# A two-layer gated transformer stack on eight cores: fp8 rounding divided between ScalarE and VectorE, and the last expert's output and the second layer norm done tile by tile

## The chip, the cores and the metric

The kernel runs on the 8 cores of one Trainium2 chip. Each core holds 4 of the 32 sequences, that is 256 tokens of 256 features, and computes the whole stack for them; the cores exchange nothing. The metric is the device time of one launch, that of the slowest core, in microseconds (us).

## The reference

The stack has four residual blocks, each behind a layer norm without weights, and each scaled by the tanh of a gate:

```
x = x + tanh(g_xattn[0]) * L0_xattn(layernorm(x), ctx)   # 16 heads of 16, 4 key heads, RMS norms, rotary, causal
x = x + tanh(g_ffn[0])   * L0_ffn(layernorm(x))          # 8 experts of width 256, top 2, gelu(gate) * up, down
x = x + tanh(g_xattn[1]) * L1_xattn(layernorm(x), ctx)   # 16 latent heads, weights folded into one query and one output matrix
x = x + tanh(g_ffn[1])   * L1_ffn(layernorm(x))          # gate, up, down of 256 x 768, weights rounded to fp8
```

In the last block every weight matrix is first rounded to float8 (e4m3, three mantissa bits) and read back as fp32: `wq = w.astype(float8_e4m3fn).astype(x.dtype)`. A value beyond the largest float8 number becomes NaN there. The kernel does this rounding with fp32 arithmetic on the chip, and each weight matrix (gate, up, down) is 128 x 1536 in the on-chip memory.

## The kernel before

The 256 tokens are two tiles of 128 (t = 0, 1). The program of each engine is written out by hand, one list of instructions for each, and the engines meet at semaphores alone; so an instruction that waits holds up everything behind it on its own engine. SP issues all loads, in the order of use, and one store at the end (L406) once both result tiles are there. PE is TensorE, DVE is VectorE, ACT is ScalarE, POOL is GpSimd.

**First layer.** Attention, then a layer norm and a router, then the loop over eight experts. In pass e TensorE does the gate and up products of expert e+1 (`up`), in three passes of high and low halves, in some passes one weight fold of the next layer (`fold_m`), and then the down of expert e (`down`). ScalarE applies Gelu, makes the high half of a later expert's weights, and evicts folds. GpSimd makes the low half (`low`). VectorE multiplies gate by up (`product_e`) and adds each expert's result to x, weighted by the router (`mix`). `down(e)` signals s_dn once, behind the matmuls of both tiles; its two tiles lie side by side in one bank of PSUM.

**Second layer.** VectorE takes bn_stats (`spread`) and their aggregates (`statistics`) and subtracts the mean into y; TensorE transposes y (`transpose_y`), ScalarE and VectorE write the high and low half of the transposed y. The folds `fold_m(7)` and `fold_out(8)` stand ahead of the transposes on TensorE. Then come the queries, the scores, a softmax in four quarters (tile t, half j), for which GpSimd does two of the shifts and two of the multiplications by the reciprocal sum, the context, and the output projection `project1`, tile by tile. VectorE adds the projected tile to x (`residual1`), and the last layer norm follows. TensorE runs 16 matmuls on zeros behind project1 (`keep_busy`, L1117) and 3 more behind the transposes. The last block has six gate/up groups (f = 0 to 5), each with Silu on ScalarE, a product and a split into halves, and then the down; the result is scaled, x is added (tile 0 on GpSimd at L491, tile 1 on VectorE at L803), and stored.

**The rounding.** A matrix is rounded in three pieces of 128x512; nine pieces in all. A piece needs six steps: two that make from the exponent of each weight the unit to which it is to be rounded (`fp8_unit`), and four that add and subtract this unit and carry overflow to NaN (`fp8_round`). All six are on VectorE for the first two pieces of the gate matrix (`gate_step`). For the six pieces of up and down, VectorE makes the units (`unit_step`) and GpSimd does the four rounding steps; for the third piece of gate as well. VectorE's steps stand between its products and mixes in passes 1 to 5, behind the second layer norm, and behind the first softmax maximum. GpSimd's stand behind its low halves and the rotary keys, and go on until the last layer norm; two shifts and two multiplications of the softmax lie between them. The gate/up matmuls of the last block wait for s_q8 >= 6, and from the third piece on for s_q8 >= 7.

Of the kernel before, what the change touches and what calls it, by code (L numbers as in the profile page):

```python
# [14 lines left out]
I32 = mybir.dt.int32  # L15
# [8 lines left out]
P = 128  # L24
# [17 lines left out]
OVERFLOW = 3.4028234663852886e38 / 464.0  # L42

RING = 4
GATE_STEPS = 14
WARM = 12, 4, 16, 3
# [88 lines left out]


def fp8_unit(vector, step, w, unit):

    if step == 0:
        return vector.tensor_scalar(unit.bitcast(I32), w.bitcast(I32), 0x7F800000, None, ALU.bitwise_and)  # L140
    return vector.tensor_scalar(unit, unit, 2.0 ** -6, 1.5 * 2.0 ** 20, ALU.max, ALU.mult)


def fp8_round(eng, step, q, w, unit, t):

    if step == 0:
        return eng.tensor_tensor(t, w, unit, ALU.add)
    if step == 1:
        return eng.tensor_tensor(t, t, unit, ALU.subtract)
    if step == 2:  # L150
        return eng.tensor_scalar(unit, t, OVERFLOW, 0.0, ALU.mult, ALU.mult)
    return eng.tensor_tensor(q, t, unit, ALU.add)
# [20 lines left out]
def build(nc, a, out, sb, sb_twice, sem, bank):  # L173
# [71 lines left out]
    unit, rounded = scratch[:, 0:FW // 3], scratch[:, FW // 3:2 * FW // 3]  # L245


    FP = FW // 3
    free = [v.rearrange(r) for v, r in ((probs[:, 0], "p h k -> p (h k)"), (krep[:], "p t g b n d -> p (t g b n d)"),
                                        (cqs[:], "p j n -> p (j n)"), (a1T, "p q n -> p (q n)"))]  # L250
    *punit, prounded = (v[:, i * FP:(i + 1) * FP] for v in free for i in range(v.shape[1] // FP))
# [34 lines left out]
    ps_d = [bank[4 + i][:].rearrange("p (t n) -> p t n", t=NT) for i in range(2)]  # L286
# [31 lines left out]
    s_kv, s_q8 = sem("kv_roped"), sem("fp8_ready_pool")  # L318
    s_exponent, s_unit, s_fp8 = sem("fp8_exponent"), sem("fp8_unit_for_pool"), sem("fp8_step")
# [36 lines left out]
    def normalise(engine, queue, t, j):  # L356

        hs = slice(H // 2 * j, H // 2 * (j + 1))
        queue.wait_ge(s_rec1[t][j], 1)
        engine.tensor_tensor(probs[:, t, hs], probs[:, t, hs], bc(rec[:, t, hs], 2, S), ALU.mult).then_inc(s_pr1[t][j], 1)  # L360

    with nc.Block() as block:

        @block.sync
        def _(sp):
# [40 lines left out]
            sp.dma_start(out.rearrange("t p c -> p t c"), oy[:]).then_inc(s_out, 16)  # L406
            sp.wait_ge(s_out, 16)

        @block.gpsimd
        def _(pool):  # L410
# [59 lines left out]
            for j in (1, 2):  # L470
                for i in range(3):
                    piece = slice(i * FP, (i + 1) * FP)
                    n = 3 * (j - 1) + i
                    pool.wait_ge(s_unit, n + 1)
                    for step in range(4):
                        chain(fp8_round(G, step, ffw[:, j, piece], ffr[:, j, piece], punit[n], prounded))
                        if n == 3 and step == 2:
                            shift1(G, pool, 1, 0)
                            normalise(G, pool, 0, 0)
                            shift1(G, pool, 1, 1)  # L480
                            normalise(G, pool, 1, 0)
                    pool.sem_inc(s_q8, 1)

            piece = slice(2 * FP, 3 * FP)
            pool.wait_ge(s_fp8, GATE_STEPS)
            for step in range(4):
                chain(fp8_round(G, step, ffw[:, 0, piece], ffr[:, 0, piece], unit, prounded))
            pool.sem_inc(s_q8, 1)
# [5 lines left out]
        def _(dve):  # L494
# [3 lines left out]
            def spread(t):  # L498
                V.bn_stats(bn[:, t], x[:, t]).then_inc(s_bn, 1)
# [100 lines left out]
            def gate_step(k):  # L600

                i, step = divmod(k, 6)
                w, q = (v[:, 0, i * FP:(i + 1) * FP] for v in (ffr, ffw))
                if k == 0:
                    dve.wait_ge(s_ff[0], 16)
                else:
                    dve.wait_ge(s_fp8, k)
                if step < 2:
                    fp8_unit(V, step, w, unit).then_inc(s_fp8, 1)
                else:  # L610
                    fp8_round(V, step - 2, q, w, unit, rounded).then_inc(s_fp8, 1)

            def unit_step(k):

                n, step = divmod(k, 2)
                j, i = 1 + n // 3, n % 3
                if step == 0:
                    dve.wait_ge(s_ff[j], 16)
                    fp8_unit(V, 0, ffr[:, j, i * FP:(i + 1) * FP], punit[n]).then_inc(s_exponent, 1)
                else:  # L620
                    dve.wait_ge(s_exponent, n + 1)
                    fp8_unit(V, 1, ffr[:, j, i * FP:(i + 1) * FP], punit[n]).then_inc(s_unit, 1)
# [61 lines left out]
            def mix(e):  # L684
                dve.wait_ge(s_dn, e + 1)
                if e:
                    dve.wait_ge(s_mix, NT * e)
                for t in range(NT):
                    V.scalar_tensor_tensor(x[:, t], ps_d[e % 2][:, t], comb[:, t, e:e + 1], x[:, t],  # L689
                                           ALU.mult, ALU.add).then_inc(s_mix, 1)  # L690
# [4 lines left out]
            for e in range(NE):  # L695
                if e + 1 < NE:
                    product_e(e + 1, 0)
                    if 1 <= e <= 5:
                        gate_step(2 * e - 2)
                    product_e(e + 1, 1)  # L700
                    if 1 <= e <= 5:
                        unit_step(2 * e - 2)
                mix(e)
                if 1 <= e <= 5:
                    gate_step(2 * e - 1)
                    unit_step(2 * e - 1)
                if e in FOLD_AT:
                    fold(FOLD_AT[e])
# [15 lines left out]
            for k in (10, 11):  # L724
                gate_step(k)
                unit_step(k)
# [29 lines left out]
            dve.wait_ge(s_q8, 2)  # L756
            maximum1(0, 0)
            shift1(V, dve, 0, 0)
            for k in range(12, GATE_STEPS):
                gate_step(k)  # L760
# [12 lines left out]
            context_low(1)  # L773
            residual1(0)
            residual1(1)
# [7 lines left out]
            y_low(2, 1)  # L783

# [21 lines left out]
        def _(act):  # L806
# [118 lines left out]
            fold(8)  # L925

# [29 lines left out]

            queries(3)
            act.wait_ge(s_r3, 1)
# [14 lines left out]
            context_high(1)  # L973
            load_table(3, ACT.Silu)

# [21 lines left out]
        def _(pe):  # L997
# [176 lines left out]
            def down(e):  # L1174
                pe.wait_ge(s_ew[1][e % RING], 16 * (e // RING + 1))
                w = raw[:, e % RING, EPARTS[1]].rearrange("p (f n) -> p f n", f=2)
                pe.wait_ge(s_ac, 2 * (e + 1))
                if e >= 2:
                    pe.wait_ge(s_mix, NT * (e - 1))
                for t in range(NT):  # L1180
                    for f in range(2):
                        last = mm(ps_d[e % 2][:, t], act_[:, e % 2, f, t * P:(t + 1) * P], w[:, f], start=(f == 0), stop=(f == 1))  # L1182
                last.then_inc(s_dn, 1)
# [12 lines left out]
            fold_out(8)  # L1196
            transpose_y(1, 0)
            transpose_y(1, 1)

# [73 lines left out]
            for f in range(FT):  # L1273
                if (CT - 1) * FI + (f + 1) * P > 2 * FP:
                    pe.wait_ge(s_q8, 7)
                if f >= NGU:
                    pe.wait_ge(s_fac, f - NGU + 1)
                for j, yy in enumerate((yhi, ylo)):
                    if f == 0:
                        pe.wait_ge((s_yh, s_yl)[j], 3 * NT)  # L1280
                    for k, w in ((0, wg), (1, wu)):
                        for c in range(CT):
                            last = mm(ps_gu[f % NGU][k], w[:, c * FI + f * P:c * FI + (f + 1) * P], yy[:, c],  # L1283
                                      start=(j + c == 0), stop=(j == 1 and c == CT - 1))
                last.then_inc(s_fgu, 1)
# [133 lines left out]
```

## Time and profile before

| | before |
|---|---|
| median of 3 runs | 135.54 us (135.46 to 136.42) |
| the profiled execution | 135.59 us |
| its span on the slowest core (core 3) | 133.8 us |
| spans of the 8 cores | 130.6 to 133.8 us |
| TensorE matmuls busy | 119.3 us, 89% |
| VectorE busy | 96.8 us, 72% |
| GpSimd busy | 74.2 us, 55% |
| ScalarE busy | 54.2 us, 40% |

The span runs from the first to the last instruction of the core; the time of the run is 1.8 us longer. Shares of busy time are means over stages with different limits. An instruction's duration includes the time in which it has started and is held up by another engine. The chain of waits follows the work that ended last back from the end; "issue" is time for which the profile shows no cause.

### The profile page before, as it was taken

The page shows a single profiled execution, that of the slowest core. Times are in us where ns is not written, and L with a number is a line of the kernel's source. Part 1 is how long each engine was busy: PE and PEld are TensorE (multiplying, and loading weights), DVE is VectorE, ACT ScalarE, POOL GpSimd, SP SyncE. Part 2 cuts the span into 40 slices and gives each one's busy share as a digit, 9 for nine tenths or more (in the row PEclk, how much of TensorE's full clock was granted, in tenths as well). Part 3 has the DMA queues.
Part 4 walks back from the last instruction along what each step waited for, and adds up shares of the span by engine and source line. Part 5 has one row for each costly group of instructions (what it writes and reads, how often), then busy time and mean ns, then how long its engine had stood idle before and what let it go on. Part 6 is the DMA issues. An engine that isn't in the chain of part 4 may idle for free.

```text
span 133.8 us, 2315 instructions; the slowest of 8 cores (130.6 to 133.8 us)
## 1 busy us (share of the span) xinstructions
PE 119.3 (89%) x863; PEld 99.0 (74%) x863; DVE 96.8 (72%) x225; ACT 54.2 (40%) x104; POOL 74.2 (55%) x77
## 2 busy tenths in 40 slices
PE   6849999999899999999999959699997999669980
PEld 2247768797599999999999939399944597249970
DVE  0759396436976356998999995887899953971862
ACT  3156266165548154254212140342696750023830
POOL 4649000043526999446999998950189998910001
PEclk9985699999999999999999999999999999967997
DMA  4999999999999681870989200000000000000002
GB/s 124 189 336 293 331 333 344 313 331 327 345 348 323 233 222 38 209 216 22 256 239 311 64 0 0 2 5 0 0 0 5 0 0 0 0 0 0 5 0 78
DMA packets 4891, 19.54 MB, mean 146 GB/s; under 512 B 528, under 2 KB 1168, under 8 KB 4240
## 3 DMA queue, kind: packets, MB, share of 16 engines
q1 hardware_dynamic: 4880, 19.40, 48.0%
q8 instruction: 7, 0.11, 0.3%
q14 instruction: 4, 0.03, 0.1%
HBM read 19.13 MB, written 0.26 MB: 145 GB/s over the span
## 4 chain that ended last, share of the span: by engine, by line
PE 70%; DVE 19%; DMA 5%; issue 3%; ACT 1%; SPq 1%
PE bank L1171 17%; PE bank L1182 11%; DMA early_inputs<-in_early 5%; PE bank L1283 5%; PE bank L1207 5%; PE bank L1235 4%; PE bank L1094 4%; PE bank L1036 3%; PE bank L1004 2%; PE bank L1117 2%; PE bank L1228 2%; PE bank L1289 2%; PE bank L1018 2%; DVE prob_sum L739 2%; DVE probs L360 2%
## 5 line engine op out<-in xcount | busy, mean ns | idle before, releaser
L444 POOL TENSOR_TENSOR expert_lo<-expert_raw,expert_hi 128x512 fp32r<-128x512 f32 x16 | 21.3, 1357 | 28.0 <-ACT expert_hi L867 20.2
L1182 PE MATMUL bank<-expert_raw,layer_weights 128*128 128x256 f32 x64 | 15.4, 383 | 1.6 <-issue 1.6
L1171 PE MATMUL bank<-yT_hi,expert_hi 128*128 128x256 f32 x64 | 14.1, 302 | 0.0
L1182 PEld LDWEIGHTS bank<-expert_raw,layer_weights 128*128 128x128 f32 x64 | 11.6, 190 | 3.3 <-issue 2.0
L1117 PE MATMUL bank<-zeros_bf 128*128 128x512 bf16 x35 | 11.9, 505 | 1.3 <-POOL zeros_bf L413 1.3
L1171 PE MATMUL bank<-yT_hi,expert_lo 128*128 128x256 f32 x64 | 12.8, 281 | 0.0
L1171 PE MATMUL bank<-yT_lo,expert_hi 128*128 128x256 f32 x64 | 12.7, 280 | 0.0
L867 ACT ACTIVATE expert_hi<-expert_raw 128x1024 fp32r<-128x1024 f32 x8 | 8.5, 1058 | 8.8 <-DMA expert_raw<-in_experts 8.8
L907 ACT ACTIVATE q_cos_sin<-bank 128x256 f32<-128x256 f32 x16 | 6.0, 380 | 13.4 <-PE bank L1171 13.4
L1171 PEld LDWEIGHTS bank<-yT_hi,expert_hi 128*128 128x128 f32 x64 | 10.2, 189 | 0.3
L1171 PEld LDWEIGHTS bank<-yT_lo,expert_hi 128*128 128x128 f32 x64 | 9.8, 188 | 0.0
L1171 PEld LDWEIGHTS bank<-yT_hi,expert_lo 128*128 128x128 f32 x64 | 9.8, 188 | 0.0
L689 DVE SCALAR_TENSOR_TENSOR x_res<-bank,comb,x_res 128x256 f32<-128x256 f32 x16 | 7.0, 474 | 3.8 <-PE bank L1182 3.8
L815 ACT ACTIVATE yT_hi<-bank 128x256 fp32r<-128x256 f32 x6 | 2.2, 384 | 17.5 <-PE bank L1111 17.5
L1117 PEld LDWEIGHTS bank<-zeros_bf 128*128 128x128 bf16 x35 | 4.2, 125 | 6.7 <-issue 3.6
L682 DVE TENSOR_TENSOR layer_weights<-q_cos_sin,bank 128x256 f32<-128x256 f32 x16 | 6.4, 409 | 3.6 <-ACT q_cos_sin L907 3.6
L491 POOL TENSOR_TENSOR y<-y,x_res 128x256 f32<-128x256 f32 x1 | 0.7, 721 | 12.5 <-DVE y L801 12.5
L1094 PEld LDWEIGHTS bank<-a1T_a,layer_weights 128*128 128x128 f32 x64 | 7.6, 192 | 0.1
L1094 PE MATMUL bank<-a1T_a,layer_weights 128*128 128x64 f32 x64 | 7.6, 271 | 0.0
L1235 PE MATMUL bank<-layer_folded 128*128 128x256 f32 x48 | 6.3, 291 | 0.0
L1235 PEld LDWEIGHTS bank<-layer_folded 128*128 128x128 f32 x48 | 5.9, 192 | 0.5 <-issue 0.5
L354 POOL TENSOR_TENSOR probs<-probs,score_max 128x512 f32<-128x512 f32 x2 | 2.1, 1044 | 7.4 <-ACT probs L954 7.4
(188 smaller groups left out, 299.3 us busy)
## 6 DMA issues: line engine op xcount, KB each, us to landing
expert_raw<-in_experts SPq DMA_DIRECT2D x8, 512.0 KB, 11.2
layer_weights<-in_layer SPq DMA_DIRECT2D x2, 1536.0 KB, 14.1
layer_weights<-in_layer SPq DMA_DIRECT2D x1, 2560.0 KB, 12.4
ffn_raw<-in_ffn SPq DMA_DIRECT2D x3, 768.0 KB, 20.1
layer_weights<-in_layer SPq DMA_DIRECT2D x2, 1024.0 KB, 18.4
expert_raw<-in_experts SPq DMA_DIRECT2D x8, 256.0 KB, 9.1
next_inputs<-in_next SPq DMA_DIRECT2D x1, 528.0 KB, 12.5
kv_in<-in_kv SPq DMA_DIRECT2D x1, 512.0 KB, 22.8
```

The lines of the kernel that those rows point to most:

```text
L444: G.tensor_tensor(wlo[:, e % RING, cols], raw[:, e % RING, cols], whi[:, e % RING, cols].bitcast(FP32), ALU.subtract).then_inc(s_wl, 1)
L682: V.tensor_tensor(act_[:, e % 2, f], gl[:, f], ps_u[e % 2][f], ALU.mult).then_inc(s_ac, 1)
L689: V.scalar_tensor_tensor(x[:, t], ps_d[e % 2][:, t], comb[:, t, e:e + 1], x[:, t], ALU.mult, ALU.add).then_inc(s_mix, 1)
L867: A.activation(whi[:, e % RING], raw[:, e % RING, EPARTS[0]], ACT.Copy).then_inc(s_wh, 1)
L907: A.activation(gl[:, f], ps_g[e % 2][f], ACT.Gelu).then_inc(s_gl, 1)
L1094: last = mm(ps_fold[i][:, n * DCTX:(n + 1) * DCTX], wq[:, h, c * P:(c + 1) * P], a2[:, h // 2, (h % 2) * DCTX:(h % 2 + 1) * DCTX], start=T ...
L1117: mm(bank[bank_i][:], zeros[:, 0:P], zeros[:], start=True, stop=True)
L1171: last = mm(dst, ww[:, c, o:o + P], yy[:, c], start=(j + c == 0), stop=(j == 2 and c == CT - 1))
L1182: last = mm(ps_d[e % 2][:, t], act_[:, e % 2, f, t * P:(t + 1) * P], w[:, f], start=(f == 0), stop=(f == 1))
L1207: last = mm(ps_qt[i][:, (q % 2) * TOK:(q % 2 + 1) * TOK], w[:, c, q * P:(q + 1) * P], yy[:, c], start=(j + c == 0), stop=(j == 2 and c == ...
L1235: last = mm(ps_y1[t], cc[:, t, q], w[:, q], start=(j + q == 0), stop=(j == 2 and q == NP - 1))
L1283: last = mm(ps_gu[f % NGU][k], w[:, c * FI + f * P:c * FI + (f + 1) * P], yy[:, c], start=(j + c == 0), stop=(j == 1 and c == CT - 1))
```

## The change

Rounding takes five instructions a piece and leaves GpSimd. ScalarE makes c = |w| * (2^20 - 2^10) with an Abs activation (`spread_`); VectorE takes max(c, least) - w (`excess`) and max(c, least) minus that (`rounded`), which leaves the rounded weight; ScalarE multiplies it by a large constant, by which too large values overflow (`overflow`); VectorE adds zero times that product (`fp8`). Pieces are numbered 0 to 8 over gate, up and down, and alternate between two pairs of buffers. Pieces 0 to 5 are done in passes 1 to 6 of the expert loop, piece 6 behind the second layer norm, pieces 7 and 8 between the context and the last block. GpSimd keeps the low halves, the rotary keys, its four softmax instructions and the last add.

The last expert's down signals each tile, and its second tile gets another bank of PSUM; VectorE runs mix, bn_stats, aggregate and y for tile 0, and then for tile 1. `fold_out(8)` goes behind the two transposes. The first warming group has 15 matmuls, not 16. Each result tile is stored by a DMA of its own.

```diff
-GATE_STEPS = 14
-WARM = 12, 4, 16, 3
+PIECES = 9
+WARM = 12, 4, 15, 3
...
-    ps_d = [bank[4 + i][:].rearrange("p (t n) -> p t n", t=NT) for i in range(2)]
+    ps_d = [[bank[4 + e % 2][:, t * C:(t + 1) * C] if e < NE - 1 or t == 0 else bank[0][:, 0:C] for t in range(NT)] for e in range(NE)]
...
                 sp.wait_ge(s_res[t], 1)
-            sp.dma_start(out.rearrange("t p c -> p t c"), oy[:]).then_inc(s_out, 16)
-            sp.wait_ge(s_out, 16)
+                sp.dma_start(out[t], oy[:, t]).then_inc(s_out, 16)
+            sp.wait_ge(s_out, 16 * NT)
...
-            for j in (1, 2):
-                for i in range(3):
...
-                    for step in range(4):
-                        chain(fp8_round(G, step, ffw[:, j, piece], ffr[:, j, piece], punit[n], prounded))
...
+            shift1(G, pool, 1, 0)
+            normalise(G, pool, 0, 0)
+            shift1(G, pool, 1, 1)
+            normalise(G, pool, 1, 0)
...
+            def excess(n):
+
+                dve.wait_ge(s_fc, n + 1)
+                V.scalar_tensor_tensor(f8t[n % 2], f8c[n % 2], F8_LEAST, ffn_piece(ffr, n), ALU.max, ALU.subtract).then_inc(s_fs, 1)
+
+            def rounded(n):
+
+                dve.wait_ge(s_fs, n + 1)
+                V.scalar_tensor_tensor(f8t[n % 2], f8c[n % 2], F8_LEAST, f8t[n % 2], ALU.max, ALU.subtract).then_inc(s_ft, 1)
+
+            def fp8(n):
+
+                dve.wait_ge(s_fz, n + 1)
+                V.scalar_tensor_tensor(ffn_piece(ffw, n), f8c[n % 2], 0.0, f8t[n % 2], ALU.mult, ALU.add).then_inc(s_q8, 1)
...
+            for e in range(NE - 1):
+                product_e(e + 1, 0)
+                if e:
+                    excess(e - 1)
+                product_e(e + 1, 1)
+                if e:
+                    rounded(e - 1)
                 mix(e)
+                if e:
+                    fp8(e - 1)
                 if e in FOLD_AT:
                     fold(FOLD_AT[e])
...
-            dve.wait_ge(s_mix, NT * NE)
-            spread(0)
-            spread(1)
-            statistics(2)
             for t in range(NT):
+                dve.wait_ge(s_dn, NE + t)
+                mix(NE - 1, (t,))
+                dve.wait_ge(s_mix, NT * (NE - 1) + t + 1)
+                spread(t)
+                dve.wait_ge(s_bn, NT * 2 + t + 1)
+                chain(V.bn_aggr(mv[:, t], bn[:, t]))
                 V.tensor_scalar(y[:, t], x[:, t], mv[:, t, 0:1], None, ALU.subtract).then_inc(s_yn, 1)
...
             dve.sem_inc(s_r3, 1)
+            excess(6)
+            rounded(6)
+            fp8(6)
...
-            dve.wait_ge(s_q8, 2)
             maximum1(0, 0)
             shift1(V, dve, 0, 0)
-            for k in range(12, GATE_STEPS):
-                gate_step(k)
...
             context_low(1)
+            for n in (7, 8):
+                excess(n)
+                rounded(n)
             residual1(0)
+            fp8(7)
             residual1(1)
...
             y_low(2, 1)
+            fp8(8)
...
+            def spread_(n):
+
+                act.wait_ge(s_ff[n // 3], 16)
+                if n >= 2:
+                    act.wait_ge(s_q8, n - 1)
+                A.activation(f8c[n % 2], ffn_piece(ffr, n), ACT.Abs, scale=F8_SPREAD).then_inc(s_fc, 1)
+
+            def overflow(n):
+
+                act.wait_ge(s_ft, n + 1)
+                A.activation(f8c[n % 2], f8t[n % 2], ACT.Copy, scale=OVERFLOW).then_inc(s_fz, 1)
...
                     gelu(e + 1)
+                if e < 6:
+                    spread_(e)
                 if e + RING < NE:
                     weights_high(e + RING)
                 if e in FOLD_AT:
                     fold(FOLD_AT[e])
+                if 1 <= e < NE - 1:
+                    overflow(e - 1)
...
             fold(8)
+            spread_(6)
...
+            overflow(6)
             queries(3)
+            spread_(7)
             act.wait_ge(s_r3, 1)
             exps1(0, 0)
...
             context_high(1)
+            spread_(8)
+            overflow(7)
             load_table(3, ACT.Silu)
+            overflow(8)
...
-                last.then_inc(s_dn, 1)
+                    if t or e == NE - 1:
+                        last.then_inc(s_dn, 1)
...
             fold_m(7)
-            fold_out(8)
             transpose_y(1, 0)
             transpose_y(1, 1)
+            fold_out(8)
...
-                if (CT - 1) * FI + (f + 1) * P > 2 * FP:
-                    pe.wait_ge(s_q8, 7)
...
             for f in range(FT - 1):
+                pe.wait_ge(s_q8, 8 if (f + 1) * C <= 2 * FP else PIECES)
                 pe.wait_ge(s_fal, f + 1)
```

## Rows read from the trace of the kernel before

**Rows 1.** Chain of waits, last experts to first queries: start us, us, what.

```profile
72.07 1.78 PE bank L1182 x8
...
78.42 1.65 issue
80.07 1.98 PE bank L1182 x8
...
82.07 0.89 DVE x_res L689 x2
...
83.77 0.26 DVE mean_var L505 x2
...
84.05 1.64 DVE y L717 x2
...
86.74 4.49 PE bank L1207 x36
```

**Rows 2.** Timeline there, VectorE and TensorE: start, us, engine, line, out<-in.

```profile
77.23 1.48 DVE L141 TENSOR_SCALAR cos_sin_qw<-cos_sin_qw 128x512 f32<-128x512 f32 x1
...
79.23 0.73 DVE L682 TENSOR_TENSOR layer_weights<-q_cos_sin,bank 128x256 f32<-128x256 f32 x2
...
83.69 1.08 PE L1104 MATMUL bank<-layer_weights 128*64 128x256 f32 x8
```

**Rows 3.** Chain of waits: the first layer norm, then the last one to the end.

```profile
31.98 0.44 DVE bn_stats L499
...
34.26 0.73 DVE y L515 x2
...
112.97 0.44 DVE bn_stats L499
...
114.54 1.12 DVE rsqrt_steps L117
...
117.92 0.42 DVE y L515
...
119.51 1.28 PE bank L1117 x3
120.79 6.18 PE bank L1283 x48
126.97 2.64 PE bank L1289 x22
```

**Rows 4.** Timeline of GpSimd beside the last layer norm, one of five instructions.

```profile
114.35 1.27 POOL L149 TENSOR_TENSOR a1T_a<-a1T_a,q_blockdiag 128x512 f32<-128x512 f32 x1
```

**Rows 5.** Busy time by stretch: its length; PE, PEld, DVE, ACT, POOL (count); clock, DMA.

```profile
48.50:70.30 21.80, 21.80 (x163) 20.97 (x162) 20.18 (x33) 7.12 (x13) 16.25 (x16) 1.00 0.65 161
...
118.40:120.80 2.40, 2.40 (x9) 1.67 (x9) 1.11 (x3) 0.77 (x2) 0.00 (x0) 0.50 0.00 0
120.80:129.60 8.80, 8.80 (x72) 8.80 (x71) 4.99 (x12) 4.80 (x12) 0.00 (x0) 0.95 0.01 2
```

**Rows 6.** Timeline, single instructions of 128x512 on VectorE and ScalarE.

```profile
56.24 0.68 DVE L147 TENSOR_TENSOR q_blockdiag<-ffn_raw,q_blockdiag 128x512 f32<-128x512 f32 x1
...
90.23 0.42 DVE L140 TENSOR_SCALAR a1T_a<-ffn_raw 128x512 int32<-128x512 int32 x1
...
93.89 0.60 ACT L929 ACTIVATE k_blockdiag<-bank 128x512 f32<-128x512 f32 x1 [2.04 <-PE bank L1207]
```

**Rows 7.** Timeline of VectorE: the two last residuals, with the idle time before.

```profile
109.57 0.48 DVE L753 SCALAR_TENSOR_TENSOR x_res<-bank,tanh_gates,x_res 128x256 f32<-128x256 f32 x1 [1.51 <-PE bank L1235]
...
112.45 0.48 DVE L753 SCALAR_TENSOR_TENSOR x_res<-bank,tanh_gates,x_res 128x256 f32<-128x256 f32 x1 [1.93 <-PE bank L1235]
```

**Rows 8.** Timeline of TensorE: the warming matmuls behind project1.

```profile
112.25 3.63 PE L1117 MATMUL bank<-zeros_bf 128*128 128x512 bf16 x16
```

**Rows 9.** Timelines of ScalarE and SP: one of four table loads, the store.

```profile
107.31 1.28 ACT L811 ACT_TABLE_LOAD   x1
...
131.23 0.40 SPq L406 DMA_DIRECT2D out<-y  x1
```

More of the change, by code:

```diff
@@ L134, in split_passes @@
     return ((w[0], y[0]), (w[1], y[0]), (w[0], y[1]))
[L137 to L152, printed above, removed]
 def stack_kernel(nc, a, out):
@@ L244, in build @@
     scratch = qbd[:].rearrange("p t g n -> p (t g n)")
-    unit, rounded = scratch[:, 0:FW // 3], scratch[:, FW // 3:2 * FW // 3]
     FP = FW // 3
-    free = [v.rearrange(r) for v, r in ((probs[:, 0], "p h k -> p (h k)"), (krep[:], "p t g b n d -> p (t g b n d)"),
-                                        (cqs[:], "p j n -> p (j n)"), (a1T, "p q n -> p (q n)"))]
-    *punit, prounded = (v[:, i * FP:(i + 1) * FP] for v in free for i in range(v.shape[1] // FP))
+    spare = krep[:].rearrange("p t g b n d -> p (t g b n d)")
+    f8c, f8t = ([v[:, k * FP:(k + 1) * FP] for v in (scratch, spare)] for k in range(2))
     heads, headsT = (krep[:, j].rearrange("p g b n d -> p (g b n d)") for j in range(2))
@@ L468, in _ @@
                     pool.wait_ge(s_kv, 2 * i + h2 + 1)
-            for j in (1, 2):
-                for i in range(3):
-                    piece = slice(i * FP, (i + 1) * FP)
-                    n = 3 * (j - 1) + i
-                    pool.wait_ge(s_unit, n + 1)
-                    for step in range(4):
-                        chain(fp8_round(G, step, ffw[:, j, piece], ffr[:, j, piece], punit[n], prounded))
[L477 to L488, printed above, removed]
+            shift1(G, pool, 1, 0)
+            normalise(G, pool, 0, 0)
+            shift1(G, pool, 1, 1)
+            normalise(G, pool, 1, 0)
             pool.wait_ge(s_scaled, 1)
@@ L598, in fold @@
                 V.tensor_tensor(lo, fold_view(i), hi.bitcast(FP32), ALU.subtract).then_inc(s_fd, 1)
[L600 to L622, printed above, removed]
+            def excess(n):
[7 more added lines that the diff above has]
+                V.scalar_tensor_tensor(ffn_piece(ffw, n), f8c[n % 2], 0.0, f8t[n % 2], ALU.mult, ALU.add).then_inc(s_q8, 1)
             for t, j in ((0, 0), (0, 1), (1, 0)):
@@ L682, in product_e, with mix @@
                 V.tensor_tensor(act_[:, e % 2, f], gl[:, f], ps_u[e % 2][f], ALU.mult).then_inc(s_ac, 1)
-            def mix(e):
+            def mix(e, tiles=range(NT)):
                 dve.wait_ge(s_dn, e + 1)
@@ L687, in mix @@
                     dve.wait_ge(s_mix, NT * e)
-                for t in range(NT):
-                    V.scalar_tensor_tensor(x[:, t], ps_d[e % 2][:, t], comb[:, t, e:e + 1], x[:, t],
+                for t in tiles:
+                    V.scalar_tensor_tensor(x[:, t], ps_d[e][t], comb[:, t, e:e + 1], x[:, t],
                                            ALU.mult, ALU.add).then_inc(s_mix, 1)
@@ L1181, in down @@
                     for f in range(2):
-                        last = mm(ps_d[e % 2][:, t], act_[:, e % 2, f, t * P:(t + 1) * P], w[:, f], start=(f == 0), stop=(f == 1))
-                last.then_inc(s_dn, 1)
+                        last = mm(ps_d[e][t], act_[:, e % 2, f, t * P:(t + 1) * P], w[:, f], start=(f == 0), stop=(f == 1))
+                    if t or e == NE - 1:
+                        last.then_inc(s_dn, 1)
             up(0)
```

21 lines of the change are left out of this document (5 added, 16 removed).

## The prediction

> **What bounds the kernel now.** The profiled execution took 135.59 us, 0.05 above the median of 135.54; its slowest core spans 133.8. The sum below goes against 135.59, so 1.8 us around the span stay as they are. I read the chain of waits first, and asked of each stage which engine ends last. Through the experts TensorE runs without a gap up to 78.4 us; there stands the only hole of that stage, 1.65 us, ahead of the last expert's down, and behind it comes a long VectorE stretch before the second layer's queries start at 86.74 [rows 1]. The timeline of VectorE gives the hole its cause: two rounding steps (the first 1.48 us) and a fold run ahead of the last two products, which end at 79.96, while the work of TensorE before it had ended at 78.42 [rows 1, 2].
>
> The second place is the last layer norm. From the start of its last bn_stats to the start of the first y it takes 4.95 us (112.97 to 117.92); the same steps in the first layer norm of this execution, with one more small instruction, take 2.28 (31.98 to 34.26) [rows 1, 3]. Instructions of 128x2 elements last 1.12 us there because VectorE and GpSimd block one another: the instruction that starts at 114.54 ends when GpSimd's rounding step, 114.35 to 115.62, ends [rows 3, 4]. TensorE meanwhile has run out of its 16 warming matmuls, and its granted clock falls to 0.50 (the 1.2 GHz level) for 118.4 to 120.8; the stretch behind it has 0.95 [rows 5]. These two places, and not the 72% that VectorE is busy, are what the change can win from.
>
> **The prices.** A piece of 128x512 weights needs three scalar_tensor_tensor instructions on VectorE and two activations on ScalarE. No row shows the first with both tensors in SBUF: the nearest is the tensor_tensor of the same size with GpSimd idle, 0.68 [rows 6]. I take 0.68. Upper end: twice the 128x256 scalar_tensor_tensor of the residual, 2 x 0.48 = 0.96 [rows 7]. Lower end: the one-tensor step of the same size, 0.42 [rows 6]. An activation of 128x512 costs 0.60 [rows 6]; all nine pieces make 27 x 0.68 = 18.4 on VectorE and 18 x 0.60 = 10.8 on ScalarE.
>
> **Pieces 0 to 5, in the expert loop: nothing.** TensorE sets the pace there. VectorE was 20.18 of 21.80 us busy from 48.5 to 70.3 with the old steps in it, and TensorE still had no gap in that stretch [rows 5]. Each product has the whole next gate/up pass of TensorE as its cover. ScalarE was busy 7.12 of 21.80 and gets some 4 x 1.2 = 4.8 more. Without the cover a pass would lose what its product is late.
>
> **The hole at 78.42: minus 1.65.** Expert 5's down ends at 73.85 [rows 1]. Behind it VectorE now has two mixes (0.89), one rounding step (0.68), a fold (0.68), a product (0.37), one more step (0.68) and the last product (0.37): 77.5, and that product's Gelu is ready by then. That is 0.9 before 78.42, so the last down starts there. What is late next is VectorE.
>
> **Tile by tile: the queries start 2.4 earlier in all.** VectorE mixes expert 6 from 78.45 to 79.35, runs fp8(5) to 80.0 and mixes tile 0 of the last expert, whose four matmuls are done by 79.4. Mix 0.47, bn_stats 0.44, aggregate 0.13 (half of 0.26 [rows 1]) and y 0.42, with a wait of 0.03 between them: y of tile 0 at 81.55, of tile 1 some 1.5 later, 83.05. The 0.42 is the y of the last layer norm, run with GpSimd idle [rows 3]; here both took 1.64, as GpSimd was rounding [rows 1]. It rounds no more, so each is 0.42. TensorE does fold 7 till about 82, transposes tile 0, waits for tile 1 (83.05 to 83.3), and then does fold 8, which is moved behind the transposes and takes 1.08 [rows 2]: queries at 84.38 against 86.74, minus 2.36. Fold 8 costs some 0.4 of that, as ScalarE's high half would let the queries start at 83.95.
>
> **Piece 6 and the softmax: plus 0.1, between 0 and 0.6.** fp8(6) waits for an overflow that stands behind the third eviction of queries on ScalarE, and the first maximum stands behind fp8(6) on VectorE; but the next maximum waits for scores from TensorE anyway. spread_(7) puts 0.60 ahead of the first exponentials on ScalarE [rows 6]; the sum that reads them has about 0.5 of that covered by the maximum in front of it. Here the Trainium skill's page "ScalarE: Activation LUTs", section "Rules for kernel authors", speaks against the change: it puts multiplications and the like on VectorE, which by its figure for bf16 is up to about 3 times as fast per element. The rows for fp32 say 0.60 against 0.42. By three times 0.42 (an estimate) this step would be 1.26, and the total 0.7 longer, 129.9.
>
> **Pieces 7 and 8 ahead of the residual: nothing, up to plus 1.4.** VectorE idled 1.51 and 1.93 before the two residuals, 3.44 in all [rows 7]. Five new steps go there, 5 x 0.68 = 3.4: just covered. At 0.96 each they take 4.8 and the layer norm is 1.4 late. Below 0.68 nothing is won, since project1 on TensorE ends last. fp8(8) goes behind y_low, where the first product waits over 2 us for Silu.
>
> **The last layer norm: minus 2.67.** GpSimd has nothing left but the last add, so 4.95 becomes 2.28. The first y ends at 118.34 - 2.36 + 0.1 - 2.67 = 113.4.
>
> **TensorE behind it: minus 1.5 more.** project1 ended at 112.4, just before the residual of 112.45 [rows 7], and now ends at 110.15; 15 warming matmuls at 3.63 / 16 = 0.227 each [rows 8] last until 113.5: the transposes wait 0.1 for them, and there is no idle time for the clock to fall in. Transposes to 114.0, three warming matmuls at 0.227 in place of 1.28 [rows 3]: the gate/up matmuls start at 114.7 instead of 120.79, minus 6.1 altogether. The stretch of 8.8 us behind it then runs at 1.00 instead of 0.95 [rows 5]: 8.8 x 0.05 = 0.44. The down's 2.64 stays [rows 3].
>
> **The store: plus 0.1, between minus 0.4 and plus 0.4.** Tile 0's issue, 0.40 on SP [rows 9], starts when GpSimd's add ends; tile 1's comes behind it, a little later than the one issue now, with half the bytes. One length of an issue either way bounds it.
>
> Sum: -6.1 - 0.44 + 0.1 = -6.4, so 135.59 - 6.4 = **129.2 us**.
>
> **Rivals.** *The rounding is not covered in the second layer.* Five steps (3.4) count in full, and fp8(6) too (0.68): 129.2 + 4.1 = 133.3. For it: the cover is as long as the work to 0.04. Against it: TensorE's project1 ends last there in the old chain, and only excess over the cover counts.
>
> *Port contention makes VectorE the bound in the loop: slower.* GpSimd still does the low halves and the kv tables there, 16.25 of the 21.80 us [rows 5]. Twelve of the new steps fall in the four passes of this stretch; each could wait for a whole GpSimd instruction of 1.27 [rows 4], 1.95 in place of 0.68. With 7.9 for eight products (0.37), four pairs of mixes (0.89) and two folds (0.68) VectorE then needs 12 x 1.95 + 7.9 = 31.3 in 21.8: TensorE loses 9.5, and the time is 138.7. It decides against the change once a step takes 1.8 on average (a loss of 7.8). The skill's "GPSIMD Engine Reference", section "8. Key points", has it that GpSimd shares its SBUF interfaces with VectorE, with contention for instructions of two SBUF inputs, which is just what the new steps are; the trace agrees with its 1.12 for 128x2. Against it: the old steps suffered the same (1.48 in place of 0.42) and held TensorE nowhere but at the end, and GpSimd's own lows are early.
>
> *Abs brings table loads.* No row has an Abs. Were it in none of the loaded tables, each spread_ would cost two loads of 1.28 [rows 9]; the one before the exponentials alone makes 129.2 + 2.6 = 131.8, and 18 loads on ScalarE, 23 us, would also delay Gelus: 132 to 137. Against it: Copy runs between Gelu and Exp with no load. The same page, section "Table sets: the hidden batching unit", lists abs as a filler of every set.
>
> *The clock falls all the same.* Then 1.1 + 0.44 are not won: 130.7. Against it: no gap of TensorE is left there.
>
> **How the numbers follow.** A measurement can tell about 1%, 1.36 us, from no change: faster is below 134.2, slower above 136.9. Forecast, with the lost clock and the step prices within their bounds, 0.73; uncovered rounding 0.18; contention 0.05; table loads 0.04. Of the uncovered case 0.02 lies above 134.2, of contention 0.01 below 136.9, and table loads split into 0.02, 0.01 and 0.01. So faster 0.73 + 0.16 + 0.02 = 0.91, same 0.02 + 0.01 + 0.01 = 0.04, slower 0.05. Upper end of the range: 129.2 + 1.4 + 0.5 + 1.5 = 132.6, with 0.96 per step, the worse softmax and the lost clock; half of the uncovered case lies below it. Lower end: the store 0.4 better, fold 8 hidden (0.4) and the softmax's blocked multiplications freed (up to 1): 127.5.
>
> **What would show it.** Right: no gap before the last down; y of the second norm at 0.42 each; GpSimd empty behind the softmax; the last norm at about 2.3 from bn_stats to y; granted clock 1.00 up to the last downs. Wrong: a gap of TensorE before an earlier down (contention), table loads beyond four, residuals that start long after project1 ends, or steps of far more than 0.68.

## The result

The time went from 135.54 us (136.64 in the median of ten runs taken beside the new kernel) to 129.45 us, the median of ten runs (129.18 to 140.81). The ratio is 0.951, with a 95% interval of 0.946 to 0.955. In some executions of an eight-core program one half of the chip runs at a lower clock; the medians hold such runs and the ratios leave them out. The profiled execution took 129.68 us, 5.91 less than the 135.59 of before. Its span on the slowest core (core 3 again) is 127.46 us instead of 133.81, and 2.22 us lie around it instead of 1.78.

The page of the new kernel, busy time by engine (us, share of the span, instructions):

```profile
PE 117.3 (92%) x862; PEld 97.4 (76%) x862; DVE 90.5 (71%) x226; ACT 64.0 (50%) x122; POOL 42.8 (34%) x49
```

GpSimd lost 31 us of work, ScalarE got 10 more. VectorE is busy for 6 us less with 226 instructions in place of 225, though its new steps are longer than the old ones; experiment 1 shows why.

The chain of waits of the new kernel, last experts to the end (start us, us, what); it answers to [rows 1, 3]:

```profile
77.53 1.74 PE bank L1165 x8
79.27 0.03 issue
...
83.34 0.36 DVE y L676
...
85.20 4.45 PE bank L1191 x36
...
98.46 1.49 POOL probs L339
...
104.74 5.75 PE bank L1219 x48
110.48 3.25 PE bank L1100 x15
113.73 0.73 PE bank L1094 x4
114.46 0.65 PE bank L1100 x3
115.11 5.84 PE bank L1265 x48
120.95 2.64 PE bank L1271 x22
```

Where the old chain had 1.65 of "issue" ahead of the last down, it now has 0.03. From project1 (L1219) on it is TensorE alone: the last layer norm has left the chain, because the 15 warming matmuls (L1100) end later than its first y, if only by 0.1.

Busy time by stretch (length; PE, PEld, DVE, ACT, POOL with counts; clock, DMA share, GB/s), against [rows 5]:

```profile
48.50:70.30 21.80, 21.80 (x162) 20.97 (x161) 18.98 (x30) 12.42 (x23) 17.82 (x16) 1.00 0.48 155
114.20:120.60 6.40, 6.40 (x52) 5.88 (x52) 4.34 (x11) 4.06 (x11) 0.00 (x0) 1.00 0.01 3
```

In the expert loop TensorE still has no gap, and VectorE has more idle time than before (18.98 busy against 20.18). In the last block the granted clock is 1.00 from the first matmul; before it was 0.50, then 0.95.

VectorE's timeline (start, us, line, operation, out<-in, idle before): two steps in the loop, one ahead of the last down, a y of the second norm, the last softmax multiplication, and the last norm from the second residual on:

```profile
50.89 1.43 DVE L576 SCALAR_TENSOR_TENSOR q_blockdiag<-q_blockdiag 128x512 f32<-128x512 f32 x1
...
53.69 1.57 DVE L581 SCALAR_TENSOR_TENSOR ffn_w<-q_blockdiag 128x512 fp32r<-128x512 f32 x1
...
75.52 0.68 DVE L581 SCALAR_TENSOR_TENSOR ffn_w<-q_blockdiag 128x512 fp32r<-128x512 f32 x1
...
81.88 0.35 DVE L676 TENSOR_SCALAR y<-x_res,mean_var 128x256 f32<-128x256 f32 x1
...
99.91 0.69 DVE L339 TENSOR_TENSOR probs<-probs,sum_recip 128x512 f32<-128x512 f32 x1
...
110.52 0.48 DVE L712 SCALAR_TENSOR_TENSOR x_res<-bank,tanh_gates,x_res 128x256 f32<-128x256 f32 x1 [0.32 <-PE bank L1219]
111.04 0.43 DVE L467 BATCH_NORM_STATS2 bn_stats<-x_res 128x6 f32<-128x256 f32 x1
...
112.19 0.16 DVE L118 TENSOR_TENSOR rsqrt_steps<-variances,rstd 128x2 f32<-128x2 f32 x1
...
113.23 0.73 DVE L483 TENSOR_SCALAR y<-x_res,mean_var,rstd 128x256 f32<-128x256 f32 x2
```

One step costs 0.68 where GpSimd is idle and 1.43 or 1.57 beside GpSimd's low halves. The 128x2 instruction that took 1.12 [rows 3] takes 0.16.

**By stage, on all eight cores.** The lengths below are worked out from TensorE's timeline of each core of the two profiled executions (us). A piece of the chain begins where the one ahead of it ends, so its stages differ from these by up to 0.5.

| stage | before, 8 cores | before, core 3 | after, 8 cores | core 3: change |
|---|---|---|---|---|
| span's start to the experts' first gate/up | 37.20 to 37.83 | 37.56 | 36.01 to 38.40 | +0.84 |
| expert loop, to the end of the last down | 42.58 to 44.66 | 44.48 | 42.57 to 42.59 | -1.90 |
| to the first query | 4.60 to 5.32 | 4.70 | 4.14 to 4.16 | -0.55 |
| to the start of project1 | 19.35 to 20.81 | 19.36 | 19.03 to 19.06 | -0.32 |
| to the last block's gate/up | 13.60 to 14.12 | 14.12 | 10.85 to 10.87 | -3.26 |
| to the end of the last down | 8.77 to 10.30 | 9.61 | 8.77 to 8.79 | -0.84 |

From the experts on that is -6.87 on core 3. The start gave 0.84 back. From the last add to the end of the span it went from 2.67 to 2.34, and around the span from 1.78 to 2.22; together +0.11. So -6.87 + 0.84 + 0.11 = -5.92, which is the difference of the two profiled times.

### The profile page after: what moved, and what is told of

Its sections match the earlier page's. It is cut to its first block, busy times and chain, and to the rows that moved or that the text cites. A ratio compares the mean times of both kernels' runs of the same rounds, so it can differ in the third digit from the quotient of the medians.

```text
span 127.5 us, 2305 instructions; the slowest of 8 cores (125.1 to 127.5 us)
## 1 busy us (share of the span) xinstructions
PE 117.3 (92%) x862; PEld 97.4 (76%) x862; DVE 90.5 (71%) x226; ACT 64.0 (50%) x122; POOL 42.8 (34%) x49
## 3 DMA queue, kind: packets, MB, share of 16 engines
q1 hardware_dynamic: 4896, 19.40, 46.5%
## 4 chain that ended last, share of the span: by engine, by line
PE 72%; DVE 13%; DMA 6%; issue 3%; POOL 2%; ACT 1%; SPq 1%
PE bank L1154 18%; PE bank L1165 10%; DMA early_inputs<-in_early 6%; PE bank L1191 5%; PE bank L1265 5%; PE bank L1219 5%; PE bank L1100 4%; PE bank L1077 4%; PE bank L1212 3%; PE bank L1019 3%; PE bank L1271 2%; PE bank L1001 2%; PE bank L1033 2%; PE bank L1010 2%; PE bank L993 2%
## 5 line engine op out<-in xcount | busy, mean ns | idle before, releaser
L427 POOL TENSOR_TENSOR expert_lo<-expert_raw,expert_hi 128x512 fp32r<-128x512 f32 x16 | 21.8, 1387 | 26.8 <-ACT expert_hi L828 18.9
L1100 PE MATMUL bank<-zeros_bf 128*128 128x512 bf16 x34 | 11.4, 498 | 1.3 <-POOL zeros_bf L396 1.3
L1100 PEld LDWEIGHTS bank<-zeros_bf 128*128 128x128 bf16 x34 | 3.9, 121 | 6.4 <-issue 3.3
L581 DVE SCALAR_TENSOR_TENSOR ffn_w<-q_blockdiag 128x512 fp32r<-128x512 f32 x5 | 4.9, 972 | 2.3 <-ACT q_blockdiag L880 2.3
L1219 PE MATMUL bank<-layer_folded 128*128 128x256 f32 x48 | 6.3, 291 | 0.0
L1219 PEld LDWEIGHTS bank<-layer_folded 128*128 128x128 f32 x48 | 5.9, 191 | 0.5 <-issue 0.5
```

The source lines that it names most:

```text
L427: G.tensor_tensor(wlo[:, e % RING, cols], raw[:, e % RING, cols], whi[:, e % RING, cols].bitcast(FP32), ALU.subtract).then_inc(s_wl, 1)
L1100: mm(bank[bank_i][:], zeros[:, 0:P], zeros[:], start=True, stop=True)
L1219: last = mm(ps_y1[t], cc[:, t, q], w[:, q], start=(j + q == 0), stop=(j == 2 and q == NP - 1))
```

## The experiments

The theory: the time was lost where GpSimd's rounding steps held up VectorE's instructions (ahead of the last down, in the second norm, in the softmax, in the last norm, and by this the clock), and it comes back because GpSimd has no rounding left. The rival: it comes back because of the new order (tile by tile, the fold behind the transposes, the separate stores).

**1. The old kernel without GpSimd's rounding.** In before:

```diff
-                    for step in range(4):
-                        chain(fp8_round(G, step, ffw[:, j, piece], ffr[:, j, piece], punit[n], prounded))
...
-                    pool.sem_inc(s_q8, 1)
+                    G.tensor_copy(ffw[:, j, piece], ffr[:, j, piece]).then_inc(s_q8, 1)
```

> The kernel before, with GpSimd's four rounding steps of seven pieces replaced by one copy each, and its four softmax instructions behind them: those seven pieces are not rounded. VectorE's own steps, the order of the last expert and of the second norm, and the one store stay as they were. Theory (the loss was the port that GpSimd's rounding held): no hole ahead of the last down (-1.65), the two y of the second norm about 0.75 instead of 1.64 (-0.9), the last softmax multiplication 0.69 instead of 1.82 (-0.4), last norm about 2.2 instead of 4.95 from bn_stats to y (-2.7), no idle time behind the warming matmuls and a granted clock of 1.00 (-1.45): 128 to 129.5 us. Rival (the gain comes from the new order and the new steps): the hole and the long norm go only in part, 131 to 134 us.

This kernel leaves out the rounding of seven of the nine pieces; GpSimd copies them. VectorE's own steps stay. Measured: 129.1 us (128.99 to 129.2), ratio 0.951 (0.944 to 0.957). The chain of waits of this kernel:

```profile
76.97 3.45 PE bank L1177 x16
...
103.95 5.74 PE bank L1230 x48
109.69 3.47 PE bank L1112 x16
113.16 0.51 PE bank L1106 x4
113.67 0.65 PE bank L1112 x3
114.32 5.84 PE bank L1278 x48
```

Busy time by engine, from its page:

```profile
PE 117.4 (92%) x863; PEld 97.8 (77%) x863; DVE 87.5 (69%) x225; ACT 53.9 (42%) x104; POOL 46.8 (37%) x56
```

VectorE has the same 225 instructions as before and is busy 87.5 instead of 96.8: 9.3 us of its busy time went with GpSimd's steps. Both last downs stand in one piece (x16, no hole between them), although VectorE's two rounding steps and the fold still stand ahead of the last two products: they take 0.68, 0.42 and 0.69 us there, and took 1.04, 1.48 and 0.68 before. The last norm is hidden behind the 16 warming matmuls. The old order has the whole gain as soon as GpSimd's steps are gone. The rival falls. This kernel rounds only two pieces to the end, so the new kernel's rounding of all nine costs at most 0.3 more than that (129.39 in experiment 9, on the same chip).

**2. The new kernel with GpSimd busy behind project1.**

```diff
+            pool.wait_ge(s_y1, 2)
+            idle = a1T.rearrange("p q n -> p (q n)")
+            for n in range(4):
+                chain(G.tensor_tensor(idle[:, 0:512], idle[:, 512:1024], cqs[:].rearrange("p j n -> p (j n)"), ALU.add))
```

> The new kernel, with four idle tensor_tensor instructions of 128x512 on GpSimd from the end of project1 on. Theory (port): the small steps of the last norm each wait for the end of a GpSimd instruction of 1.27, bn_stats to y takes 4 to 5 us instead of 2.2, TensorE runs out of warming matmuls for some 2 us, its granted clock falls to 0.50, and the time is 3 to 4.5 us above the new kernel's 129.45. Rival (the order of the steps made the norm short): within 0.5 us of it.

Measured: 133.52 (133.18 to 133.87), ratio 0.983 (0.976 to 0.991), so 4.1 more than the new kernel. The chain of waits of its slowest core:

```profile
110.58 0.44 DVE bn_stats L472
...
111.53 1.23 DVE rstd L116
...
112.98 1.12 DVE rsqrt_steps L120
...
114.12 1.32 DVE rsqrt_steps L122 x2
...
115.86 0.42 DVE y L488
...
118.72 6.01 PE bank L1270 x48
```

From bn_stats to y it takes 5.28, against 4.95 before and 2.19 in the new kernel, with instructions of two elements a partition that last 1.12 to 1.23. Four idle GpSimd steps (5.30 us), which nothing waits for, bring back what the change had won there. The stage of project1 and the last norm is 13.93 to 14.44 on the eight cores and the last block 8.77 to 10.30, about the old lengths.

The Trainium skill's "GPSIMD Engine Reference", section "8. Key points", says that GpSimd shares its SBUF interfaces with VectorE, with contention for VectorE's instructions of two SBUF inputs or in a two-port mode. This trace agrees, with 1.12 beside GpSimd and 0.16 without it for the same 128x2 tensor_tensor.

**3. The fold ahead of the transposes again.** `fold_out(8)` moved back in front of `transpose_y` in the new kernel:

```diff
+            fold_out(8)
             transpose_y(1, 0)
             transpose_y(1, 1)
-            fold_out(8)
```

> The new kernel, with fold 8 ahead of the transposes again. My reading of the trace: TensorE waits 0.8 for the second y, and the fold's 1.0 fits between fold 7 (ends 82.5) and there almost whole: queries 0.4 to 0.6 earlier, 128.9 to 129.1 us. The change's reading (the transposes come first because the half that ScalarE makes of them is waited for): queries 0.3 to 0.6 later, 129.7 to 130.1.

Measured: 129.27 (128.79 to 129.84), ratio 0.952 (0.946 to 0.958). The chain of waits:

```profile
82.37 1.01 PE bank L1087 x8
83.39 0.38 PE bank L1094 x2
...
84.07 0.39 ACT yT_hi L776
...
84.59 4.54 PE bank L1191 x36
```

The stage before the queries is 3.95, against 4.14. The fold's 1.01 now runs while TensorE waits for the second y, and ScalarE's high half comes last instead. So the move behind the transposes costs 0.19 and wins nothing. The sign is the predicted one, at half the size (0.4 in the prediction, 0.4 to 0.6 expected here), and too small to be told by the time.

**4. The second norm for both tiles together.**

```diff
+            dve.wait_ge(s_dn, NE + 1)
+            mix(NE - 1)
+            dve.wait_ge(s_mix, NT * NE)
+            spread(0)
+            spread(1)
+            statistics(2)
             for t in range(NT):
-                dve.wait_ge(s_dn, NE + t)
-                mix(NE - 1, (t,))
...
```

> The new kernel, with the last expert's two mixes together and the second norm over both tiles, as before; the signals of each tile and the banks stay. My reading: the queries wait for both tiles, and VectorE's sum of instructions is the same with fewer waits between them, so the second y ends 0.2 to 0.4 earlier than tile by tile: 129.1 to 129.4 us. The change's reading (tile by tile lets the transposes of the first tile start early): queries 0.4 to 1.0 later, 129.9 to 130.5.

Measured: 129.58 in the median of four runs (129.13 to 143.32); ratio 0.953 (0.946 to 0.960). The stage before the queries is 4.07, against 4.14, less than the 0.2 to 0.4 expected. Tile by tile is worth nothing here: counted from the start of the experts, the first of the last two mixes starts 0.33 earlier, and the second y still ends 0.07 later.

**5. Five warming matmuls instead of 15** (`WARM = 12, 4, 5, 3`).

> The new kernel, with 5 warming matmuls behind project1 in place of 15, so that TensorE is idle for some 2.1 us before the last transposes; nothing else on GpSimd or VectorE changes. Theory (part of the gain was the clock, which falls when TensorE idles there): granted clock 0.50 behind the gap, three warming matmuls 1.28 instead of 0.65, 1.2 to 1.6 us above the new kernel, 130.6 to 131.1. Rival (the clock was no part of it, the matmuls only waited for the norm): 129.3 to 129.5, with the clock at 1.00.

Measured: 130.42 (130.09 to 130.75), ratio 0.965 (0.958 to 0.972): 1.0 more than the new kernel, below the 1.2 to 1.6 of the theory and above the 129.5 of the rival. The timeline of TensorE on its slowest core, core 0, shows the gap; then busy time by stretch on core 0 and, in the last line, on core 3:

```profile
112.39 0.77 PE L1094 MATMUL bank<-early_inputs,y 128*128 128x128 f32 x4 [2.14 <-DVE y L483]
...
113.60:115.00 1.40, 1.40 (x7) 1.26 (x6) 1.04 (x3) 0.00 (x0) 0.00 (x0) 0.50 0.00 0
115.00:117.00 2.00, 2.00 (x13) 2.00 (x13) 0.48 (x1) 0.47 (x1) 0.00 (x0) 0.59 0.00 0
...
113.60:115.00 1.40, 1.40 (x12) 1.28 (x11) 1.07 (x3) 0.04 (x2) 0.00 (x0) 1.00 0.00 0
```

Core 0 was granted 0.50 (the 1.2 GHz level) behind its gap of 2.14, and its last block took 10.20. The other seven had a gap of 2.13, kept 1.00 and took 8.77 to 8.79. So the cover of TensorE is needed, but its loss shows on one core of eight in this execution, and that core sets the time. The run of 130.75 has no trace; four of its cores have a mean granted clock of 0.957 to 0.959, as core 0 has here (0.957), and the other four 0.966 to 0.973.

**6. Two more idle steps ahead of the residuals**, two scalar_tensor_tensor of 128x512 between `rounded(8)` and `residual1(0)`.

> The new kernel, with two further idle scalar_tensor_tensor of 128x512 on VectorE ahead of the first of the two last residuals. Theory (the five steps there are covered by project1 with 0.3 left, as the idle time before the second residual shows): the second residual is 1.22 - 0.32 = 0.9 late, TensorE's gap of 0.8 is too short for the clock to fall, 130.3 us. Rival (the steps there are paid in full): 1.2 to 1.4 above, 130.7 to 130.9. Third reading (much cover left): no change.

Measured: 130.48 (130.06 to 130.9), ratio 0.965 (0.958 to 0.973). VectorE's timeline:

```profile
108.96 1.28 DVE L735 SCALAR_TENSOR_TENSOR a1T_a<-cos_sin_qw,x_rotated 128x512 f32<-128x512 f32 x2
...
111.61 0.48 DVE L712 SCALAR_TENSOR_TENSOR x_res<-bank,tanh_gates,x_res 128x256 f32<-128x256 f32 x1
```

The second residual has no idle time before it any more, where the new kernel has 0.32. The stage of project1 and the last norm grew from 10.86 to 11.65, by 0.79 of the 1.28 put in. So 0.49 of it was still covered: the five steps of the change fit, and not one more of 0.68. TensorE had a gap of 0.77 behind its warming matmuls, and the granted clock stayed at 1.00 on all cores.

**7. One store instead of two**, as in the kernel before.

> The new kernel, with the result stored by one DMA of both tiles again. From the trace: the end of the span comes 2.38 us behind the last addition with two stores and 2.66 with one in the old kernel. Theory (the half-sized last store lands earlier): 2.6 to 2.7 in this run, 0.3 above, 129.7 us. Rival (that difference is chance, or belongs to the old kernel): 2.3 to 2.45, 129.4.

Measured: 129.79 (129.37 to 130.23), ratio 0.961 (0.949 to 0.973). The page's rows of the store, of the new kernel first and then of this one (issues, KB each, median us from issue to landing):

```profile
out<-y SPq DMA_DIRECT2D x2, 128.0 KB, 1.8
```

```profile
out<-y SPq DMA_DIRECT2D x1, 256.0 KB, 2.2
```

Half the bytes land 0.4 sooner. From the last add to the end of the span it is 2.67 with one store and 2.34 with two, on the slowest cores. This agrees with a gain of some 0.3, which the times of the two kernels (129.79 against 129.39 to 129.45) do not contradict and do not prove.

**8. fp8(5) behind both y, and 14 and 2 warming matmuls**, with **9. the new kernel once more** beside it on the same chip.

```diff
-WARM = 12, 4, 15, 3
+WARM = 12, 4, 14, 2
...
-                if e:
+                if 1 <= e < NE - 2:
                     fp8(e - 1)
...
+            fp8(5)
```

> The new kernel, with the last step of piece 5 behind both y of the second norm instead of ahead of the last expert's mixes, and 14 and 2 warming matmuls in place of 15 and 3. Theory (VectorE ends last before the queries, and the warming matmuls end last, by 0.1 and 0.2, around the last transposes): queries 0.55 earlier, gate/up 0.8 earlier, 128.5 to 128.8 us. Rival (fold 8 or ScalarE's halves end last instead): 129.1 to 129.4. If fewer warming matmuls let the clock fall: above 130.

> The new kernel unchanged, for comparison on the same chip: 129.2 to 129.7 us by every theory.

Measured: 129.27 (129.04 to 129.44) against 129.39 (129.17 to 129.87); ratios 0.956 (0.953 to 0.959) and 0.957 (0.954 to 0.961). The stage before the queries fell from 4.14 to 3.77 on every core, by 0.37 of the 0.55 expected. The chain of waits around the last norm shows why fewer warming matmuls gave nothing:

```profile
112.75 0.42 DVE y L483
...
113.22 0.76 PE bank L1095 x4
113.98 0.43 PE bank L1101 x2
...
114.55 5.92 PE bank L1266 x48
```

With 14 matmuls in the first group the last norm ends last, and the transposes start when its y is there; behind the two of the second group TensorE waits 0.14 for ScalarE's halves of the transposed y. So the stage stays at 10.86. In the time 0.12 is seen of the 0.37, which these runs cannot tell from nothing; the experts' start alone differs by more between the cores (36.01 to 38.40 in the table).

**10. One idle GpSimd step behind its last softmax multiplication.**

```diff
+            G.tensor_tensor(idle[:, 0:512], idle[:, 512:1024], cqs[:].rearrange("p j n -> p (j n)"), ALU.add)
```

> The new kernel, with one idle tensor_tensor of 128x512 on GpSimd right behind its last softmax multiplication, where the old kernel had a rounding step. Theory (the softmax got 0.4 shorter because nothing of GpSimd holds up VectorE's last multiplication): that multiplication takes 1.7 to 1.9 instead of 0.69, project1 starts 0.3 to 0.4 later behind the queries, 129.8 us. My prediction's reading (the first context matmul ends later than it anyway): project1 0 to 0.2 later, 129.4 to 129.6. If VectorE gets hold of the port first, the multiplication stays at 0.69 and the run tells nothing.

Measured: 130.0 (129.95 to 130.05), ratio 0.962 (0.946 to 0.979). The timelines of VectorE and of GpSimd:

```profile
99.56 1.81 DVE L339 TENSOR_TENSOR probs<-probs,sum_recip 128x512 f32<-128x512 f32 x1
...
99.55 1.26 POOL L458 TENSOR_TENSOR a1T_a<-a1T_a,cos_sin_qw 128x512 f32<-128x512 f32 x1
```

The multiplication that takes 0.69 in the new kernel takes 1.81, as it did before beside GpSimd's rounding, and the stage to project1 grows from 19.04 to 19.40. That is the 0.32 that this stage had won.

**11. The old kernel with the new order alone** (last expert and second norm tile by tile, `fold_out(8)` behind the transposes; the old rounding).

> The old kernel, with its old rounding, and of the change only the last expert and the second norm tile by tile and fold 8 behind the transposes. Theory (these two are worth nothing by themselves): hole of 1.65 and long last norm stay, queries within 0.5 of the old kernel's 8.3 us behind the last mix but one, 135 to 136 us, ratio to the old kernel 0.995 to 1.005. Rival (the new order is a good part of the gain): queries 1 us or more earlier, 133.5 to 134.5, ratio below 0.99.

Its four runs took 135.21 to 142.96, beside 134.56 to 139.42 for before on the same chip, and give no ratio, so the time decides nothing. The stages of its profiled execution (138.08) say more. The one before the queries, which the new order touches, is 4.35 to 4.40 on five cores and 4.95 to 5.31 on three; its median is 4.39, against 4.71. The others are spread over the cores as before (loop 42.58 to 44.97, last norm 13.59 to 14.13, last block 8.78 to 10.20). So the new order alone gave some 0.3 in one stage, and in the chain of waits the hole ahead of the last down was still there, with 2.14 us.

## Why the prediction was right, and where not

The forecast of 129.2 lies 0.25 below the median, and its mechanism, GpSimd's rounding that holds up VectorE, is what experiments 1 and 2 show from both sides. Three of its steps missed all the same: the softmax, the store, and the time around the span. Point by point, on core 3:

- **The hole at 78.42: right.** It is 0.03 instead of 1.65. More is known of it now. The prediction laid it on two steps and a fold ahead of the last products (the 1.48 is the second of the two; the first took 1.04). In experiment 1 the same three stand there and leave no hole, so it came from GpSimd's hold on them and not from their place. And in the profiled execution of before it lies between 0 and 1.84, by core; three cores have none.
- **Queries 2.36 earlier than the old ones, hole and norm together: right.** The two stages give 2.45. Shifted by the later start (0.84), the predicted 84.38 is 85.22; the chain has 85.20. The step behind it, that the fold costs 0.4 there, was 0.19 (experiment 3).
- **Piece 6 and the softmax, plus 0.1: missed, in sign.** The stage became 0.32 shorter. The failed step is the sentence that the activations lengthen this stretch by what is not covered, with the blocked multiplications kept for the lower end of the range alone. The last of these, 1.81 before, stood on the path to project1, and fell to 0.69; the sum had put this at nothing. Experiment 10 puts it back and gets 0.36.
- **Five steps ahead of the residuals, nothing: right, with 0.32 idle left** where the working left 0.04. The price of 0.68 was exact, and an activation took 0.62 for 0.60. By the rule of the Trainium skill's page "ScalarE: Activation LUTs", section "Rules for kernel authors", which the prediction weighed as three times 0.42, it would have been 1.26 (an estimate); the measured 0.62 decides.
- **The last norm, minus 2.67: right.** From bn_stats to y it took 2.19, for 2.28 predicted. **TensorE behind it and the clock: right, slightly too large.** From the start of project1 to the last down 4.10 was won; the steps add up to 2.67 + 1.17 + 0.44 = 4.28, as 6.1 - 2.36 + 0.1 - 2.67 = 1.17. The clock is 1.00 throughout.
- **The store, plus 0.1, and the 1.8 us around the span, which were to stay: both missed, and their sum is right by luck.** Inside the span 0.33 was won, which agrees with the half-sized store that lands sooner (experiment 7); around the span 0.44 was lost. All runs of before show 1.7 to 1.9 around the span and all of the new one 2.2 to 2.4. This does not go with the stores: with one store it is 1.8 in experiment 1 and 2.2 to 2.3 in experiment 7, with two it is 1.9 in experiment 2. It goes with GpSimd's list: where that is the new kernel's own, in experiments 3 to 9, it is 2.2 to 2.7, and with four more GpSimd instructions (experiment 2) or one (experiment 10) it is 1.85 to 1.88 again. Why was not found; in experiment 10 the span itself ends 0.75 later although the last add ends when it did in the new kernel (125.14 and 125.12).
- **Not in the working: the start of the experts.** It is 0.84 later on core 3, and 2.4 apart between the cores. Over the kernels and cores profiled here, old and new, it lies between 35.6 and 38.7; that the change moved it is not shown. What it goes with can be read: between 14 and 20 us into the span the granted clock was 1.00 on the four cores that start at 36.01 to 36.38, and in the mean 0.89, 0.83, 0.77 and 0.72 on those that start at 37.16, 37.30, 38.11 and 38.40 (1.00 is the 2.4 GHz level, 0.50 the other). What lowers the clock there was not tried. With the loop no longer held up by a different amount on each core, the core that starts last now ends last.

So part of the agreement is luck: the softmax gave 0.42 more than its term, the start took 0.84, and the two misses at the end cancel. The rivals did not come. *Contention in the loop* was real in size, 0.68 to 1.57 a step in that stretch with a mean of 1.08, but short of the 1.8 from which it decides; TensorE has no gap there. *Table loads by Abs* stayed away. What the prediction calls "the same page" there is the Trainium skill's "ScalarE: Activation LUTs", which lists abs as a filler of every set of tables, and the trace agrees with it: four loads, as before the change. The row of the profile's page (count, then us in all and mean ns):

```profile
L772 ACT ACT_TABLE_LOAD x4 | 5.1, 1283 | 0.8 <-PEq L1393 0.7
```

*Uncovered rounding* begins 0.49 further on, by experiment 6. *The clock* of the last block fell only in runs in which TensorE's cover ran out, as in experiments 2 and 5.

## What to carry to other kernels

An engine that is off the chain can still lengthen another's smallest instructions: when a chain of 128x2 steps takes over 1 us each, read the timeline of GpSimd beside it before anything else, and test by replacing its work with one copy or by adding an idle step. In this kernel the new order added nothing that the times could tell, and leaving GpSimd idle gave it all. Where the steps went mattered in one place: ahead of the residuals one more of 0.68 would no longer have been covered (experiment 6). When a change removes delays that differ by core, ask which core ends last then; its start becomes the next term of the sum.

## What the runs showed of the hardware

- Without GpSimd's rounding the stages from the experts to the last down are equal on eight cores within 0.03 us (expert loop 42.57 to 42.59); with it the same stage spreads by 2.1 (42.58 to 44.66), although all cores run the same program on equal shapes.
- A VectorE instruction that meets a GpSimd step of some 1.27 was held up by much the same amount at two very different sizes: 0.16 became 1.12 at 128x2, and 0.69 became 1.81 at 128x512.
- After a gap of 2.14 us in TensorE's work on core 0 the granted clock was 0.50 and then 0.59, while it stayed 1.00 on the seven other cores of the same execution, which run the same program and had a gap of 2.13. In experiment 2 the gap was 3.04 to 3.05 on all eight; the last block took 8.78 on four of them and 9.36 to 10.30 on the other four.
